# 36 stored units, a second bank for layer 2, two picks on VectorE and a new order in a fused attention and expert kernel

### What does this kernel compute?

```python
x = x + conv(ln_c(x))            # means over time -> q, k -> softmax over channels -> values, times a sigmoid gate
t = to_tokens(x)                 # (4, 8192, 128)
u = ln_t(t)
w = softmax(mean(u, axis=batch) @ Wr + br)          # one weight for each token and expert
h = relu(bn1(einsum('bfd,edh->bfeh', u, W1) + b1))  # layer 1
h = relu(bn2(einsum('bfeh,ehk->bfek', h, W2) + b2)) # layer 2
y = einsum('bfeh,ehd->bfed', h, Wo) + bo            # layer 3
t = t + einsum('bfed,fe->bfd', y, w)
```

### What does the change do?

- STORE goes from 32 to 36: units 32 to 35 (batch 2, first half, experts 0 to 3) are stored too. They come first in the order of layer 3 of the stored units (STORED). Odd ones, 33 and 35, go as one float32 matmul, even ones as three matmuls. Units 33 and 35 also get their layer 1 low part from GpSimd. Fresh units are now 28.
- Layer 2 alternates between two PSUM banks from unit 22 on, not from unit 32. The second is the bank of the time sums, free once the last batch's sums are read; the last batch's routing logits move to a bank of the attention.
- The bias rows (bo_rows, bo_copy) are two steps in the order, one for each half, instead of one.
- Two of the picks (the Newton steps and the column masks of batch 0's last two pieces) are on VectorE instead of one.
- In batch 0, VectorE copies three of four groups of k instead of two.
- To make room, the split tokens of batch 1 move to memory that the stored low parts reuse later, and the DMA scratch is set to 1,024.
- PLAN, the order on all engines, is new throughout; there are 89 matmul steps on zeros instead of 85.

```diff
@@ -30,9 +30,10 @@
...
 UPB = E * HALVES
-STORE = 32
+STORE = 36
 OUT_SLOTS = 3
 STORED_SLOTS = 2
+SECOND_BANK = 22
 SPANS = 2
...
@@ -50,12 +51,16 @@
...
-ON_VECTOR = PIECES_OF[CPB - 1] - 1
+ON_VECTOR = (PIECES_OF[CPB - 1] - 2, PIECES_OF[CPB - 1] - 1)
...
-FIRST_OVER = STORE - 8
+STORED = tuple(range(2 * UPB, STORE)) + tuple(range(2 * UPB))
+EXTRA = STORE - 2 * UPB
+FIRST_OVER = 24
+SECOND_OVER = 32
...
-    "busy": (0, 1, 2, 3, 4, 5, 6, 7, 8, 9, 10, 11, 12, 13, 14, 15, 16, 17, 18, 19, 20, 21, 22, 23, 24, 25, 26, 28, 29,
...
-    "bo_rows": (235,),
-    "layer3": (None,) * 32 + (239, 240, 241, 242, 250, 251, 257, 262, 265, 270, 271, 276, 277, 282, 283, 290, 303,
...
-    "layer3_stored": (243, 244, 245, 248, 255, 256, 260, 261, 281, 285, 286, 287, 288, 289, 291, 292, 293, 295, 299,
...
-    "newton": (23,),
-    "bo_copy": (151,),
-    "pick": (0, 1, 2, 3, None, 6, 9, 11, 13, 15, 17, 19, 22, 25, 26, 28, 30),
+    "busy": (0, 1, 2, 3, 4, 5, 6, 7, 8, 9, 10, 11, 12, 13, 14, 15, 16, 17, 18, 19, 20, 21, 22, 23, 24, 26, 27, 28, 29,
...
+    "bo_rows": (246, 247),
+    "layer3_stored": (250, 251, 266, 272, 273, 276, 282, 294, 295, 296, 298, 299, 300, 301, 302, 303, 315, 322, 328,
...
+    "layer3": (None,) * 36 + (254, 255, 256, 258, 262, 264, 268, 270, 275, 278, 286, 290, 306, 308, 309, 310, 313,
...
+    "newton": (22, 23),
+    "bo_copy": (156, 158),
+    "pick": (0, 1, 2, None, None, 5, 6, 8, 11, 13, 15, 16, 18, 20, 26, 28, 29),
...
@@ -178,7 +183,7 @@
...
 def build_program(bacc):
-    nc = bacc.Bacc("TRN2", target_bir_lowering=False, num_devices=CORES)
+    nc = bacc.Bacc("TRN2", target_bir_lowering=False, num_devices=CORES, dynamic_dma_scratch_size=1024)
...
@@ -217,7 +222,7 @@
...
         x1 = sb("x1", [C, B, N])
-        xn_late = [[sb(f"xn_{kind}{b}", [C, N], F32R) for b in range(1, B)] for kind in ("hi", "lo")]
+        xn_late = [[sb(f"xn_{kind}{b}", [C, N], F32R) for b in range(2, B)] for kind in ("hi", "lo")]
         w_hi = [sb(f"w{n}_hi", [P, E, P], F32R) for n in range(2)]
...
@@ -264,11 +269,12 @@
...
         s_p, sb = scope()
+        xn_second = [sb(f"xn_{kind}1", [C, N], F32R) for kind in ("hi", "lo")]
         xn_early = [sb(f"xn_{kind}0", [C, N], F32R) for kind in ("hi", "lo")]
...
         s_p.close()
-        xn_hi, xn_lo = ([early] + late for early, late in zip(xn_early, xn_late))
+        xn_hi, xn_lo = ([early, second] + late for early, second, late in zip(xn_early, xn_second, xn_late))
         s_l, sb = scope()
...
@@ -319,7 +325,7 @@
...
-            return 2 if u < STORE or u % 2 == 0 else 0
+            return 2 if u < SECOND_BANK or u % 2 == 0 else 0
...
@@ -327,14 +333,14 @@
...
-            return ps[:, (3 if b < STORE // UPB else 5) + j]
+            return ps[:, (3 if b < 2 else 5) + j]
...
-            bank = tok_ps[:, 0] if b < B - 1 else ps[:, 0]
+            bank = tok_ps[:, 0] if b < B - 1 else att_ps[:, 0]
             return bank[:, 0:GROUP], bank[:, GROUP:2 * GROUP]
...
@@ -360,6 +366,10 @@
...
             return slice(j * BANK, (j + 1) * BANK)
+        def k_first(b):
+            return HG // 2 if b else HG - 1
...
@@ -465,8 +475,6 @@
...
         HG = HEADS // FH
-        K_FIRST = HG // 2
-        Q_COPIES = FH + HG - K_FIRST
         W1, W2 = range(2)
...
@@ -485,12 +493,12 @@
...
-            return n - (n > ON_VECTOR)
+            return n - sum(1 for v in ON_VECTOR if v < n)
...
-            if n == ON_VECTOR:
-                eng.wait_ge(rstd_vector_ready, 1)
+            if n in ON_VECTOR:
+                eng.wait_ge(rstd_vector_ready, ON_VECTOR.index(n) + 1)
             elif n >= 0:
...
@@ -635,12 +643,13 @@
...
                     if s == "weigh_stored":
-                        bb, e, j = place(b)
+                        a = STORED[b]
+                        bb, e, j = place(a)
                         pool.wait_ge(route_loaded[j][e], 16)
-                        pool.wait_ge(h2_ready, b + 1)
-                        pool.tensor_tensor(h2[b][:], h2[b][:], w_buf[:, e, columns(j)], ALU.mult).then_inc(stored_weighed, 1)
+                        pool.wait_ge(h2_ready, a + 1)
+                        pool.tensor_tensor(h2[a][:], h2[a][:], w_buf[:, e, columns(j)], ALU.mult).then_inc(stored_weighed, 1)
                     if s == "stored_low_even":
-                        a = 2 * b
+                        a = STORED[2 * b]
                         pool.wait_ge(stored_hi_ready, b + 1)
...
@@ -685,34 +694,39 @@
...
-                        pe.wait_ge(logits_added, B)
+                        pe.wait_ge(xm_ready, B)
                     pe.wait_ge(h1_hi_ready, u + 1)
...
-                def layer3_stored(a):
+                def layer3_stored(n):
+                    a = STORED[n]
                     b, e, j = place(a)
-                    if e == 0:
+                    if e == 0 and b == 2:
+                        pe.wait_ge(bo_sum_ready, HALVES)
+                    if e == 0 and b < 2:
...
                         wait(pe, out_ready, ADDED.index((b - 1, j)) + 1 if b else 0)
-                    if a == 0:
+                    if n == 0:
...
                     z = acc(b, j)
+                    last = closing[b, j] == ("layer3_stored", n)
                     if a % 2:
-                        pe.wait_ge(stored_weighed, a + 1)
-                        pe.matmul(z, wo_raw[:, e], h2[a][:], start=(e == 0), stop=(e == E - 1)).then_inc(stored_added, 1)
+                        pe.wait_ge(stored_weighed, n + 1)
+                        pe.matmul(z, wo_raw[:, e], h2[a][:], start=(e == 0), stop=last).then_inc(stored_added, 1)
                     else:
-                        hi = stored_hi[:, a // 2 % STORED_SLOTS]
-                        pe.wait_ge(stored_hi_ready, a // 2 + 1)
+                        hi = stored_hi[:, n // 2 % STORED_SLOTS]
+                        pe.wait_ge(stored_hi_ready, n // 2 + 1)
                         pe.matmul(z, wo_hi[:, e], hi, start=(e == 0), stop=False)
                         pe.matmul(z, wo_lo[:, e], hi, start=False, stop=False)
-                        pe.wait_ge(stored_lo_even, a // 2 + 1)
-                        pe.matmul(z, wo_hi[:, e], stored_lo[a][:], start=False, stop=(e == E - 1)).then_inc(stored_added, 1)
+                        pe.wait_ge(stored_lo_even, n // 2 + 1)
+                        pe.matmul(z, wo_hi[:, e], stored_lo[a][:], start=False, stop=last).then_inc(stored_added, 1)
...
@@ -721,14 +735,23 @@
...
                         pe.wait_ge(bo_sum_ready, HALVES)
-                    if e == 0 and b > STORE // UPB:
+                    if u == STORE:
+                        pe.wait_ge(stored_added, 1)
+                    if e == 0 and b == B - 1:
                         pe.wait_ge(out_ready, ADDED.index((b - 1, j)) + 1)
                     z = acc(b, j)
+                    last = closing[b, j] == ("layer3", u)
                     pe.wait_ge(h2_hi_ready, n + 1)
...
                     pe.wait_ge(h2_lo_ready, n + 1)
-                    pe.matmul(z, wo_hi[:, e], h2_lo[:, n % OUT_SLOTS], start=False, stop=(e == E - 1)).then_inc(fresh_added, 1)
+                    pe.matmul(z, wo_hi[:, e], h2_lo[:, n % OUT_SLOTS], start=False, stop=last).then_inc(fresh_added, 1)
+                closing = {}
+                for s, i in in_order(TENSOR_STEPS):
+                    if s in ("layer3", "layer3_stored"):
+                        bb, _, j = place(STORED[i] if s == "layer3_stored" else i)
+                        closing[bb, j] = s, i
...
@@ -748,8 +771,8 @@
...
                         bb, q = divmod(k, CPB)
-                        if b == ON_VECTOR:
-                            pe.wait_ge(pick_vector_ready, 1)
+                        if b in ON_VECTOR:
+                            pe.wait_ge(pick_vector_ready, ON_VECTOR.index(b) + 1)
                         else:
...
@@ -774,8 +797,8 @@
...
                     if s == "scores":
-                        pe.wait_ge(q_ready, Q_COPIES * (b + 1))
-                        pe.wait_ge(k_ready, K_FIRST * (b + 1))
+                        pe.wait_ge(q_ready, sum(FH + HG - k_first(i) for i in range(b + 1)))
+                        pe.wait_ge(k_ready, sum(k_first(i) for i in range(b + 1)))
                         for m in range(FH):
...
@@ -830,7 +853,7 @@
...
                         if b == B - 1:
-                            pe.wait_ge(xm_ready, B)
+                            pe.wait_ge(attn_T_ready, B)
                         else:
...
@@ -856,8 +879,7 @@
...
                         pe.wait_ge(xn_lo_ready, HALVES * B)
-                        for i in range(HALVES):
-                            pe.matmul(acc(B - 1, i), bo[:], route_T[:, columns(i)], start=True, stop=True).then_inc(bo_sum_full, 1)
+                        pe.matmul(acc(B - 1, b), bo[:], route_T[:, columns(b)], start=True, stop=True).then_inc(bo_sum_full, 1)
                     if s == "busy":
...
@@ -921,7 +943,7 @@
...
                         act.wait_ge(proj_full, 2 * b + 2)
```

(131 more changed lines are left out.)

### What did one profiled run look like?

The page is one execution under the profiler, slowest core; times in us unless marked ns, Lnnn a source line. Parts: engine busy times, 40 slices in busy tenths (PEclk is TensorE's granted clock), DMA queues, the critical chain, the costliest instruction groups (busy, mean ns, idle before and its releaser), DMA issues.

```text
span 249.1 us, 4869 instructions; the slowest of 8 cores (244.5 to 249.1 us)
## 1 busy us (share of the span) xinstructions
PE 231.0 (93%) x1613; PEld 173.7 (70%) x1613; DVE 183.8 (74%) x493; ACT 150.0 (60%) x372; POOL 133.9 (54%) x187
## 2 busy tenths in 40 slices
PE   8489999999999979999867989999999999999994
PEld 8378878766867666788535665677777667777862
DVE  0596699997999999974677445557899258599882
ACT  2013896687786888878957686625456244474540
POOL 3147103467536483554063224897999999992020
PEclk9859999999999999999999799799999999999999
DMA  6999997408848446002000008980100020101002
GB/s 178 272 305 314 351 328 239 176 3 266 261 151 288 142 186 234 0 3 84 4 1 1 0 9 128 298 252 3 73 13 0 1 87 0 42 1 42 3 0 84
DMA packets 8048, 30.02 MB, mean 121 GB/s; under 512 B 1032, under 2 KB 1104, under 8 KB 6104
## 3 DMA queue, kind: packets, MB, share of 16 engines
q1 hardware_dynamic: 8024, 29.72, 37.9%
HBM read 27.58 MB, written 2.13 MB: 119 GB/s over the span
## 4 chain that ended last, share of the span: by engine, by line
PE 69%; DVE 8%; ACT 8%; DMA 7%; issue 3%; POOL 2%; SPq 2%; DVEq 0%; ACTq 0%; POOLq 0%
DMA w_T_sb<-w_T 7%; PE ps L690 6%; PE ps L693 6%; PE ps L669 6%; PE ps L708 6%; PE ps L691 5%; PE ps L672 5%; PE ps L670 5%; PE ps L760 4%; PE ps L731 3%; PE ps L728 3%; PE ps L729 3%; PE ps L815 3%; PE ps L773 2%; DVE h_lo L1185 2%
## 5 line engine op out<-in xcount | busy, mean ns | idle before, releaser
L1040 DVE BATCH_NORM_STATS2 bn<-ring 128x6 f32<-128x256 f32 x128 | 45.1, 411 | 10.7 <-DMA ring<-x_pos 10.6
L641 POOL TENSOR_TENSOR h<-h,w_buf 128x512 f32<-128x512 f32 x32 | 40.7, 1297 | 3.9 <-DMA w_buf<-route_rows 3.9
L635 POOL TENSOR_TENSOR h_lo<-h_raw,h_hi 128x512 fp32r<-128x512 f32 x16 | 20.7, 1294 | 38.3 <-ACT h_hi L972 38.3
L1185 DVE SCALAR_TENSOR_TENSOR h_lo<-ps,h_hi 128x512 fp32r<-128x512 f32 x48 | 32.4, 684 | 8.9 <-ACT h_hi L974 8.9
L974 ACT ACTIVATE h_hi<-ps 128x512 fp32r<-128x512 f32 x48 | 28.0, 595 | 15.1 <-PE ps L672 9.7
L992 ACT ACTIVATE h_hi<-ps 128x512 fp32r<-128x512 f32 x32 | 19.2, 599 | 26.3 <-DVE ps L1192 24.5
L1192 DVE SCALAR_TENSOR_TENSOR ps<-ps,prm,w_buf 128x512 f32<-128x512 f32 x32 | 23.6, 758 | 12.3 <-PE ps L693 11.9
L690 PE MATMUL ps<-h_hi,w_hi 128*128 128x512 f32 x64 | 29.3, 458 | 0.7 <-ACT h L982 0.2
L645 POOL TENSOR_TENSOR stored_lo<-h,stored_hi 128x512 fp32r<-128x512 f32 x16 | 20.7, 1298 | 15.8 <-ACT stored_hi L987 15.6
L669 PE MATMUL ps<-xn_hi,w_hi 128*128 128x512 f32 x64 | 28.1, 439 | 0.8 <-DVE h_lo L1185 0.6
L693 PE MATMUL ps<-h_lo,w_hi 128*128 128x512 f32 x64 | 26.7, 417 | 0.9 <-DVE h_lo L1185 0.9
(11 more groups left out here) (145 smaller groups left out, 479.6 us busy)
## 6 DMA issues: line engine op xcount, KB each, us to landing
ring<-x_pos SPq DMA_DIRECT2D x15, 1024.0 KB, 7.1
w_buf<-route_rows SPq DMA_DIRECT2D x16, 256.0 KB, 8.6
x<-x_chan SPq DMA_DIRECT2D x4, 512.0 KB, 11.4
x_own<-x_own_in SPq DMA_DIRECT2D x4, 512.0 KB, 12.1
out<-x SPq DMA_DIRECT2D x8, 256.0 KB, 2.1
ring<-x_pos SPq DMA_DIRECT2D x2, 512.0 KB, 13.9
w_T_sb<-w_T SPq DMA_DIRECT2D x2, 512.0 KB, 15.4
wqk_sb<-wqk_T SPq DMA_DIRECT2D x1, 512.0 KB, 16.9
```

Of the source, the lines that this page charges most:

```text
L641: pool.tensor_tensor(h2[b][:], h2[b][:], w_buf[:, e, columns(j)], ALU.mult).then_inc(stored_weighed, 1)
L1040: op = dve.bn_stats(bn6[:, n % 2, h], chunk_view(k)[:, h].rearrange("p c j -> p (c j)"))
L1185: dve.scalar_tensor_tensor(h1_lo[:, b % 2], ps[:, bank1(b)], 0.0, h1_hi[:, b % 2].bitcast(F32), ALU.max, ALU.subtract).then_inc(h1_lo_read ...
```

### How fast was the old version?

| | before |
|---|---|
| median of 3 runs | 250.62 us |
| the profiled execution's own time | 250.88 us |
| its span, slowest core (all cores) | 249.1 us (244.5 to 249.1) |
| PE busy | 231.0 us, 93% |
| DVE busy | 183.8 us, 74% |
| ACT busy | 150.0 us, 60% |
| POOL busy | 133.9 us, 54% |
| mean granted TensorE clock, slowest core | 0.973 |
| the chain that ended last, by engine | PE 69%, DVE 8%, ACT 8%, DMA 7%, issue 3%, POOL 2% |

### What was predicted before the run?

TensorE was taken to bound the kernel: 250.6 - 3.0 (gaps) - 0.3 (picks and start) + 0.3 (float32 layers 3) = 247.6, put at 248.0 us allowing for other cores' limits, with a range of 244.5 to 251.8 us.

### Faster or slower?

The kernel now needs 0.57% more time.

The kernel after took 251.48 us (median of 7 runs) against 250.33 us for the kernel before (median of 7). The ratio is 1.0057 with a 95% interval of 1.003 to 1.0084: slower by about 1.4 us, where 248.0 us, 2.6 us faster, was predicted.

The account below looks back on a forecast made before the run.

Parts of the forecast that it names:

- the gaps from 120 to 160 us are filled: Last batch's attention and routing: four more units run layers 1 and 2 early, returning 2 to 4 of 8.15 us.
- nothing behind 160 us takes it back except perhaps GpSimd: After 160 us: TensorE taken as without gaps; the strongest way to a slower time was waiting for GpSimd's stored units.
- no gap from 160 us on: TensorE after 160 us: claimed to have no gap, 20.00 of 20 us busy in the window at 200.
- GpSimd as the strongest way to the other side: Behind the routing: 7.8 us more GpSimd work, TensorE waits for stored units, about 253.5 us; slower by over 1%: 0.15.
- The start, 0.3 us better with two picks on VectorE: Start of the kernel: two picks on VectorE and the new order there may give 0.3 us.
- Two float32 layers 3 more, 0.3 us: Layer 3 of two more odd units: float32 holds TensorE 0.86 us against 0.72 us for three split matmuls, adding 0.3 us.
- The range to 251.8 us: Whole kernel: upper end of the predicted range, 244.5 to 251.8 us around 248.0 us.

### Why was the prediction wrong?

**The main cause.** The change made TensorE wait for the routing weights, and that wait took more than the filled gaps had won. With 36 stored units the first unit that is weighed directly in PSUM belongs to expert 4, whose row of weights is the fifth to be loaded, and not to expert 0, whose row is the first. VectorE then stood 6.8 us for it on the slowest core and TensorE 3.3 us (0.8 to 4.7 us by core), with the clock at half its rate for some microseconds around or behind it on six of the eight cores. With input rows in place of the routing weights, loaded early so that no unit waits for a row, the kernel after took 248.67 us instead of 251.48 us, a ratio to the kernel before lower by 1.3% or 3.3 us, while the kernel before did not gain from early rows (ratio 1.0017). With nothing changed but that its first directly weighed unit also waits for the fifth row, the kernel before took 255.48 us, 5.6 us more.

**Step by step.**

- *That the gaps from 120 to 160 us are filled, worth some 3 us.* This held, and was more than forecast: from 120 to 155 us TensorE's idle time fell from 5.20 to 1.75 us and its loss to the clock from 0.68 to nothing, 4.1 us together. By 155 us the kernel after had 6.6 layers more behind it in the mean of the cores, a lead of 4.6 us. With the wait for the rows out of both kernels the change is worth 2.3 us (0.9924 / 1.0017), close to the net gain of 2.6 us that was forecast.
- *That nothing behind 160 us takes it back except perhaps GpSimd.* This is the step that failed. The prediction read "no gap from 160 us on" as a property of the stage. It was a property of the distance: the rows had been in place just before TensorE came. The first weighing before was near 152.6 us, and GpSimd already stood 3.9 us at the rows, which is in the page of the kernel before. The change moved both ends of that distance. It brought TensorE forward by 4.6 us of work and put back the first weighing by 7.9 us: 2.5 us because the weights are ready later in the new order, in which the last batch's sums come 3.6 us later, and 5.4 us mostly through the row's place. The row that this weighing needs landed at 149.8 us before and at 160.5 us after, so 2.8 us of slack were used up and nothing was left. The prediction had no term for this wait. The diff said so in one constant, the number of stored units: unit 36 modulo 8 is expert 4.
- *GpSimd as the strongest way to the other side, at 253.5 us.* The load came about where it was put: the last weighing of a stored unit starts at 233.1 us in the mean and not at 221.7 us, 11.4 us later where 7.8 us were forecast, and GpSimd is busy 14.30 us of the 15 us from 220 us on. But behind the wait for the fifth row TensorE had no further wait over 0.1 us on any core. In the one run in which TensorE did wait for GpSimd, with expert 4's row loaded second, GpSimd was itself standing at a row. The other side was reached by a way that was not named.
- *The start, 0.3 us better with two picks on VectorE.* It was worse: TensorE's idle time in the first 60 us rises from 5.84 to 7.71 us, its longest wait for a pick from 4.8 to 5.9 us on the slowest cores. Between 60 and 120 us 0.8 us come back.
- *Two float32 layers 3 more, 0.3 us.* A float32 layer 3 holds TensorE for 0.86 us after as before, as the row "184.94 0.86 PE ps L722 x2" of the chain after shows, against 3 x 0.24 us for one in three matmuls. The Trainium skill, FP8 and Floating Point Precision, section TensorE Precision Notes, counts four passes for true FP32. Four times the 0.24 us of one split matmul would be an estimate of 0.96 us; the trace has 0.86 us, and the measurement decides. The term was right and too small to matter.
- *The range to 251.8 us* held the time, and the outcome within 1% had a chance of 0.37; but the chance of 0.48 for faster by over 1% was too high, since it rested on the gap's stage alone. That 251.48 us lies in the range is luck: the wait that put it there was not in the forecast.

**The clock.** On the slowest core the granted clock was 0.50, the level of 1.2 GHz in place of 2.4 GHz, ahead of the long wait and again behind it, and matmuls started 0.43 us apart there, not 0.23 us; between the two, while TensorE stood for the row, it was 1.00. Three windows of that core:

```profile
158.00:160.50 2.50, 2.50 (x7) 1.97 (x6) 0.00 (x0) 0.00 (x0) 2.22 (x3) 0.50 1.24 157
161.50:164.00 2.50, 0.26 (x1) 0.00 (x0) 1.10 (x2) 0.31 (x1) 0.04 (x1) 1.00 0.86 269
164.50:171.00 6.50, 5.93 (x14) 4.68 (x15) 4.82 (x8) 3.77 (x7) 4.19 (x4) 0.50 1.06 168
```

The first fall, near 157.5 us, came behind a gap of 0.37 us for the route's transfer and 1.98 us of bias rows; what brought it is not shown. On the five other cores where it fell, it did so within 0.6 us of the end of the wait. On two it did not fall, with waits of 0.8 and 2.5 us. The Trainium skill, TensorE: Matmul & The Clock Gate, section HAM oscillation, describes matmuls that start at half the clock after a wait for a transfer. The trace agrees in kind on those cores, and so do the means of what was lost to the clock between 155 and 180 us: 1.9 us with the wait, 3.7 us with expert 4's row loaded last, 1.1 us with the rows early.

**What stays open.** The 2.5 us by which the weights come later were not undone by themselves, so the 3.3 us are the price of place and lateness together; loading expert 4's row second or third instead of fifth gave back 1.4 to 1.6 us and left TensorE 2.2 to 2.7 us idle in the mean of the cores, mostly at other units. The second bank from unit 22, the two picks, the split of k and the smaller DMA scratch were not run alone. The second bank can't be taken out by itself: the new order asks for two layer 2 results before the first is read.

### What carries over to other kernels?

A stage without gaps can be one that is barely fed in time. When a change brings an engine to a stage earlier, look up when the inputs of that stage land, and count how far off they are; the page of before showed GpSimd waiting 3.9 us for the very rows that later held up TensorE. When a constant that splits work in two is moved, check which piece is now the first on the far side, and what it needs that the old first piece did not, in particular in a series of transfers with a fixed order. Where a metric is the slowest of eight cores, look at the longest span beside the mean: in the profiled executions the mean span rose by 0.3 us and the longest by 1.4 us.

### What did the runs show of the hardware?

- Sixteen loads of 256 KB each, every one a row of 2 KB read for 128 partitions, on eight cores at about the same time: the median time from issue to landing was 7.4 to 11.5 us by core before and 9.7 to 12.5 us after. On core 3 after, VectorE's first row, the fifth, landed 8.6 us behind the time at which GpSimd could start on the first (162.9 against 154.3 us). In the mean of the cores after, the eight rows of the first half landed at 152.2, 153.2, 156.6, 157.2, 160.5, 161.1, 163.1 and 163.8 us, so in pairs; what makes the pairs is open.
- A place in the order of issue has no single price. From first to fifth it was 8.3 us, 2.1 us a place, on one core as in the mean. Moving a row from fifth to eighth made it 3.0 us later, 1 us a place, and moving one from fifth to second made it land 4.6 us earlier (155.9 against 160.5 us), 1.5 us a place; the row that had been second then landed third, 3.4 us later than before (156.6 against 153.2 us).
- The store of the routing weights, 32 KB, took 2.06 us from issue to landing, and every row is behind it. With sixteen early row loads issued ahead of it on the same engine, it took 10.24 us on one core. The Trainium skill, DMA: Bandwidth & Descriptors, section Anatomy of one DMA, gives about 2.0 us of fixed cost for one issued from GpSimd; the 2.06 us, issued from SyncE, agree.
